# GpSimd makes 384 of the 1024 columns of one half-height product of each twist

## The diff under test

GpSimd gets, for each of the twelve twists, the last 384 columns of the second half-height product. It does them in two operations: it adds the offset to the lower 64 partitions of the tanh tile in place, and multiplies by the state into the upper 64 partitions of the `change` tile. VectorE makes the other 640 columns in one operation as before, and waits for GpSimd's part before the full-height step. The work that GpSimd has in this stage is put in a new order: the copies of `spread` come ahead of the second `kept` copy, and each of the last two squares comes between two shares.

```diff
+    ext_in, lifted, shared = sem("ext_in"), sem("lifted"), sem("shared")
+    OWN_SHARE = T // 8 * 5
...
+        def share_of_twist(n, k):
+            z = n % 2
+            t, out = th[z][k][:, :, :].rearrange("p h t -> p (h t)"), state(2 * z + k)
+            if n < 2 and k == 0:
+                pool.wait_ge(offs, z + 1)
+            pool.wait_ge(squashed[z], squash_count(n, f"t{k}"))
+            if n > 0:
+                pool.wait_ge(twisted[1 - z], batch_count(n - 1, k))
+            low_half, cols = slice(0, P // 2), slice(OWN_SHARE, T)
+            pool.tensor_scalar(t[low_half, cols], t[low_half, cols], offset[low_half, 2 * z + k:2 * z + k + 1], None,
+                               ALU.add).then_inc(lifted, 1)
+            pool.wait_ge(lifted, 2 * n + k + 1)
+            pool.tensor_tensor(change[k].rearrange("p h t -> p (h t)")[P // 2:P, cols], t[low_half, cols], out[low_half, cols],
+                               ALU.mult).then_inc(shared, 1)
...
         pool.wait_ge(*attended["side_in"])
-        squares(0)
+        square_of(0, 0)
+        square_of(0, 1)
         pool.wait_ge(xs1_rdy, 1)
         pool.tensor_copy(kept[0], half(OWN, 0)).then_inc(saved, 1)
+        for b in range(2):
+            spread(pool, s, b)
         pool.wait_ge(side_act, act_count("xt31"))
         pool.tensor_copy(kept[1], half(OWN, 1)).then_inc(saved, 1)
-        for b in range(2):
-            spread(pool, s, b)
-        squares(1)
+        share_of_twist(0, 0)
+        for n in range(2, ROUNDS):
+            share_of_twist(n - 2, 1)
+            if n in (3, 4):
+                pool.wait_ge(shared, 2 * (n - 2) + 2)
+                square_of(1, n - 3)
+            share_of_twist(n - 1, 0)
+        share_of_twist(ROUNDS - 2, 1)
+        share_of_twist(ROUNDS - 1, 0)
+        share_of_twist(ROUNDS - 1, 1)
+        pool.wait_ge(shared, 2 * ROUNDS)
...
             low_half, high_half = slice(0, P // 2), slice(P // 2, P)
-            for dst, src in ((low_half, high_half), (high_half, low_half)):
-                ins = nc.vector.scalar_tensor_tensor(moved[dst, :], t[src, :], offset[src, 2 * z + k:2 * z + k + 1],
-                                                     out[src, :], ALU.add, ALU.mult)
+            for dst, src, cols in ((low_half, high_half, slice(0, T)), (high_half, low_half, slice(0, OWN_SHARE))):
+                ins = nc.vector.scalar_tensor_tensor(moved[dst, cols], t[src, cols], offset[src, 2 * z + k:2 * z + k + 1],
+                                                     out[src, cols], ALU.add, ALU.mult)
             links.after(ins)
+            dve.wait_ge(shared, 2 * n + k + 1)
             nc.vector.scalar_tensor_tensor(out, moved, slope[:, 0:1], out, ALU.mult, ALU.add).then_inc(twisted[z], 1)
```

More of the change, by code:

```diff
@@ L1344, in middle @@
     xs1_rdy, saved, sq_rdy, peak_turned = (sem(x) for x in ("xs1_rdy", "saved", "sq_rdy", "peak_turned"))
-    ext_in = sem("ext_in")
+    ext_in, lifted, shared = sem("ext_in"), sem("lifted"), sem("shared")
+    OWN_SHARE = T // 8 * 5
     stored = [s[f"stored1{hf}"] for hf in range(2)]
@@ L1401, in pool_part, with square_of @@
     def pool_part(pool):
[L1402 to L1406, removed]
+        def square_of(hf, z):
+            pool.wait_ge(side_act, act_count(f"{'qk'[z]}3{hf}"))
+            high = parts[hf][:, z, 0, :].bitcast(F32)
+            pool.tensor_tensor(square[hf][:, z, :], high, high, ALU.mult).then_inc(sq_rdy, 1)
+        def share_of_twist(n, k):
[12 more added lines that the diff above has]
+                               ALU.mult).then_inc(shared, 1)
         pool.wait_ge(*attended["pv_done"])
         pool.wait_ge(*attended["side_in"])
-        squares(0)
+        square_of(0, 0)
+        square_of(0, 1)
         pool.wait_ge(xs1_rdy, 1)
         pool.tensor_copy(kept[0], half(OWN, 0)).then_inc(saved, 1)
+        for b in range(2):
+            spread(pool, s, b)
         pool.wait_ge(side_act, act_count("xt31"))
         pool.tensor_copy(kept[1], half(OWN, 1)).then_inc(saved, 1)
-        for b in range(2):
-            spread(pool, s, b)
-        squares(1)
+        share_of_twist(0, 0)
[9 more added lines that the diff above has]
+        pool.wait_ge(shared, 2 * ROUNDS)
     def act_part(act):
```

## The program it belongs to

```python
for _ in range(3):
    tf = sigmoid(gelu(gelu(gelu(out @ w1 + b1) @ w2 + b2) @ w3 + b3) @ w4 + b4)   # one number per token
    coupling = 0.1 + adaptive_range * (0.7 * gf + 0.3 * tf - 0.5) * 2.0
    o_r, o_i, p_r, p_i = split(out, 4, axis=-1)
    out = out + coupling * concatenate([p_r, -p_i, -o_r, o_i], axis=-1)           # the twist
```

## The kernel as it stood

| what | value |
|---|---|
| median of three runs | 891.39 us (890.6 to 891.73) |
| profiled execution, its own time | 893.24 us |
| span of the profile | 891.5 us |
| mean granted TensorE clock | 0.982 |
| busy in the span | ScalarE 831.3, TensorE 784.3, VectorE 399.2, GpSimd 218.6 us |
| busy in the 61 us from 552 to 613 us | VectorE 53.84, TensorE 52.55, ScalarE 45.50, GpSimd 14.86 us |

### Its profile

The page is one execution under the profiler, slowest core; times in us unless marked ns, Lnnn a source line. Parts: engine busy times, 40 slices in busy tenths (PEclk is TensorE's granted clock), DMA queues, the critical chain, the costliest instruction groups (busy, mean ns, idle before and its releaser), DMA issues.

```text
span 891.5 us, 22254 instructions
## 1 busy us (share of the span) xinstructions
PE 784.3 (88%) x9422; PEld 307.2 (34%) x9422; DVE 399.2 (45%) x862; ACT 831.3 (93%) x929; POOL 218.6 (25%) x260
## 2 busy tenths in 40 slices
PE   3949999899999999999999999997888888878876
PEld 2412434233343334333343433223333333323322
DVE  7820163544547652667437487995121121121122
ACT  7759999999999999999999996769999999999996
POOL 2201120121202040202303022203343344334343
PEclk9969999999999999999999999998999999999999
DMA  7882020020200300202000017000202112022000
GB/s 186 283 286 45 2 76 3 6 72 3 77 26 25 124 2 2 101 25 94 32 3 24 26 50 216 24 25 1 76 2 88 51 39 88 20 69 89 13 1 25
DMA packets 31949, 53.46 MB, mean 60 GB/s; under 512 B 5480, under 2 KB 16360, under 8 KB 31848
## 3 DMA queue, kind: packets, MB, share of 16 engines
q1 hardware_dynamic: 31848, 52.01, 18.5%
HBM read 31.29 MB, written 20.71 MB: 58 GB/s over the span
## 4 chain that ended last, share of the span: by engine, by line
PE 69%; ACT 19%; issue 3%; DVE 3%; ACTq 0%; DVEq 0%
PE c_ps L1214 26%; PE c_ps L1199 13%; ACT c_ring L1894 11%; PE c_ps L112 10%; PE c_ps L2086 9%; PE c_ps L2047 7%; ACT c_ring L1001 5%; PE c_ps L1619 2%; DVE early L1564 1%; PE c_ps L1634 1%; PE c_ps L1626 1%; ACT xs L1901 1%; ACT c_ring L1422 1%; DVE y L1567 1%; ACT ext L1006 0%
## 5 line engine op out<-in xcount | busy, mean ns | idle before, releaser
L1001 ACT ACTIVATE c_ring<-c_ps 128x1024 f32<-128x1024 f32 x512 | 473.8, 1035 | 10.9 <-PE c_ps L1199 10.5
L1894 ACT ACTIVATE c_ring<-c_ps 128x1024 f32<-128x1024 f32 x288 | 268.7, 1050 | 7.1 <-PE c_ps L2047 6.0
L1214 PE MATMUL c_ps<-c_ring,vt 128*18 128x256 f32 (+1 forms) x3072 | 273.0, 459 | 0.0
L1199 PE MATMUL c_ps<-q_st,k_st 32*128 32x512 f32 x1024 | 131.5, 502 | 28.2 <-ACT c_ring L1001 22.9
L2086 PE MATMUL c_ps<-c_ring,vt 128*18 128x256 f32 (+3 forms) x1856 | 152.8, 437 | 1.2 <-DVE ext L1953 0.3
L1919 POOL TENSOR_SCALAR_AFFINE_SELECT c_ring<-c_ring 128x512 f32<-128x512 f32 x128 | 87.1, 700 | 186.2 <-ACT c_ring L1894 186.2
L2047 PE MATMUL c_ps<-q_st,k_st 32*128 32x512 f32 (+3 forms) x768 | 79.6, 418 | 46.2 <-ACT c_ring L1894 45.6
L1214 PEld LDWEIGHTS c_ps<-c_ring,vt 128*18 128x18 f32 x3072 | 65.4, 97 | 144.2 <-issue 104.3
L1199 PEld LDWEIGHTS c_ps<-q_st,k_st 32*128 32x128 f32 x1024 | 50.8, 184 | 144.9 <-ACT c_ring L1001 135.7
L1027 POOL TENSOR_TENSOR early<-early 128x512 f32<-128x512 f32 x32 | 38.4, 1199 | 179.4 <-DVE early L1138 179.4
L2047 PEld LDWEIGHTS c_ps<-q_st,k_st 32*128 32x128 f32 x768 | 38.6, 185 | 108.4 <-ACT c_ring L1894 95.5
(11 more groups left out here) (238 smaller groups left out, 729.1 us busy)
## 6 DMA issues: line engine op xcount, KB each, us to landing
q_st<-q_hl SPq DMA_DIRECT2D x48, 256.0 KB
k_st<-k_hl SPq DMA_DIRECT2D x48, 256.0 KB
q_hl<-parts SPq DMA_DIRECT2D x12, 512.0 KB, 4.1
k_hl<-parts SPq DMA_DIRECT2D x12, 512.0 KB, 4.3
q_hl<-early SPq DMA_DIRECT2D x4, 512.0 KB, 4.9
k_hl<-early SPq DMA_DIRECT2D x4, 512.0 KB, 5.3
out_dram<-x SPq DMA_DIRECT2D x7, 256.0 KB, 4.5
x<-in_L_attn_x_dram SPq DMA_DIRECT2D x3, 512.0 KB, 5.5
```

Of the source, the lines that this page charges most:

```text
L1001: nc.scalar.activation(probs[t % RING][:, 2 * pair:2 * pair + 2, :], scores[unit % SLOTS][:, :, :], ACT.Exp).then_inc(expd, 1)
L1199: ins = nc.tensor.matmul(scores[(2 * t + i // 2) % SLOTS][:, i % 2, :], k_st[part, g, kt * P:(kt + 1) * P], q_st[part, g, qh * HALF:(qh + ...
L1214: ins = nc.tensor.matmul(o_ps[32 * h:32 * h + 2 * W9, c0:c1], vt[b % 2][:, kt, gp, h, W9 * gs:W9 * gs + 2 * W9], probs[t % RING][:, h, c0: ...
L1894: nc.scalar.activation(probs[t % RING][:, first:first + 2, :], scores[unit % SLOTS][:, :, :], ACT.Exp).then_inc(expd, 1)
```

## Forecast, written ahead of the run

No engine is full; a chain of waits through TensorE, ScalarE and VectorE's twists bounds the stage. Two pairs move the end between 0.9 us less and 1.3 more; with 0.4 for selects, about +0.5: 891.9 us, range 889.4 to 895.2.

## On the chip

The kernel now needs 0.69% more time.

The changed kernel takes 897.74 us (median of five runs, 896.99 to 899.12) where the kernel before takes 891.39 us: a ratio of 1.0069, with an interval of 1.0058 to 1.0081. It is 6.2 us slower, outside the range that was given.

The account below looks back on a forecast made before the run.

Parts of the forecast that it names:

- the slowdown of VectorE: Twists on the path: VectorE loses 0.3 to 0.7 us per pair by contention with GpSimd.
- the delay of the next attention: Start of the next attention: selects start later behind GpSimd's last share; 0.4 us allowed.
- the wait for GpSimd's share: First twist of a pair: GpSimd's two operations take 2.3 to 3.0 us, 0.2 to 0.9 us late.
- Four twists of twelve are on the path: Coupling networks: eight half-height products (10.3 us) and full-height steps (4.55 us) on the path mean four of twelve twists.
- Each twist takes 0.48 us off VectorE: Second product of each twist: 640 columns for 1024, 0.80 us for 1.28; 1.9 us over four twists.
- the one case that it had seen: VectorE's full-height step beside GpSimd's square took 1.96 us, 0.67 us more.
- the add (of the offset, 64 x 384): GpSimd's share of a twist: undisturbed 0.55 us, or more than 0.8 us if like the 128-column operation with scalar operands.
- its way to a slower end, at 895 us: High fixed add cost, first shares about 1 us late, selects held over 2 us, TensorE waiting for masks; slower 0.32.

## Review

### Why the prediction was wrong

The forecast was no difference, 891.9 us with a range up to 895.2; the time is 897.74 us, 6.2 us over the kernel before. The main cause is that GpSimd's add and multiply and VectorE's two-input operations slow each other when they run at the same time, so that the split saves nothing and GpSimd's share comes late. The loss lies in two places: the twists on the path, 3.2 us with the shares of rounds 0 to 4 alone (894.41 us), and the start of the next attention, which GpSimd's last shares hold up, 3.7 us with the shares of round 5 alone (895.14 us). In the twists the slowdown is shown by two kernels in which VectorE does all the products itself and waits for nothing: with an add and a multiply beside it the kernel takes 4.4 us more (895.91 us); with memsets of 0.95 us each in their place, which read no data, nothing more (891.66 us, ratio 0.9997). At the start of the attention the late share is shown, and how much of its lateness is this slowdown is an estimate. Two steps of the forecast carry the miss, the slowdown of VectorE (put at 0.3 to 0.7 us per pair, measured 1.03 us) and the delay of the next attention (put at 0.4 us, measured about 3 us); a third, the wait for GpSimd's share, was too small by less (0.2 to 0.9 us, measured 1.17 us).

- **Four twists of twelve are on the path.** Right. In the changed kernel the chain of waits passes through the same two pairs of twists (the twists of two batches, one behind the other), and each pair is longer, by 1.3 and 1.2 us.

- **Each twist takes 0.48 us off VectorE.** Slightly too much. The 640-column product takes 0.88 us with GpSimd idle, so 0.40 us is saved, 1.6 us on four twists.

- **VectorE pays 0.3 to 0.7 us per pair by contention.** Too little. In the first pair the products of the two twists take 2.41 and 2.94 us, where 1.28 + 0.88 = 2.16 us would do for each: 1.03 us for one pair, more than the 0.80 us that the split saves. The forecast had charged only the full-height step, by the one case that it had seen, a square beside that step. But GpSimd works for 2.34 + 0.99 + 2.32 + 1.19 us of the pair's 9.83 us (8.50 before), beside all four products of VectorE. The full-height step beside the square, from which the price was taken, lasts 1.95 us before and after, so it adds nothing.

- **GpSimd is 0.2 to 0.9 us late for the first twist of a pair.** The mechanism was right, the size too small: 1.17 us, twice on the path. The mis-sized term is the add (of the offset, 64 x 384), put at 0.55 us, or above 0.8 us. It takes 1.24 us with VectorE idle and 2.32 us when it starts together with VectorE's product of 1.28 us. The 0.55 us came from a select of 512 columns, another operation; the 128-column row with scalar operands at 798 ns was the better guide. Without the contention the share would be 1.24 + 1.00 us and a gap of 0.08 us, 2.32 us against VectorE's 2.16 us. So by this estimate most of the wait is contention too: it isn't a second cause. Adding up the first pair: 0.80 us saved, 1.03 us of slower products, 1.17 us of waiting is 1.40 us more, and the trace shows 1.33.

- **The selects of the next attention start later, 0.4 us allowed.** This step failed most. The start of the attention takes 14.23 us instead of 11.15, 3.1 us more. GpSimd's last share ends at 611.20 us, so the first select (the masking of the exponentials) starts 6.82 us after the first exponential instead of 2.01 us. While TensorE waits 1.95 us for the first mask it makes no scores either, and ScalarE, whose exponentials set the pace there, idles 2.72 and 1.58 us instead of 0.70 and 0.69. Of the 3.1 us about 2.2 us lie ahead of TensorE's first product with the masked tile, and about 0.9 us behind it, where TensorE is at half clock until past 616 us (before: until past 612 us). The forecast named late selects as its way to a slower end, at 895 us, with the right mechanism, but left them out of the sum. GpSimd's idle row before the first select, 23.3 us, had told that it was free when the attention began; after the change it had four operations of 7.3 us to make from 603.65 us on, 2.31 + 1.00 + 2.32 + 1.66. At their times with VectorE idle they would be 4.5 us, and by this estimate, with the gaps between them and a select of 1.1 us, the first select would be over at about 609.6 us, before TensorE's scores end at 610.48 us; so here too the contention would be what turns a late helper into a wait. No run showed that part by itself.

- **The reordered copies and squares.** The forecast put no price on them, and they have none that shows: with GpSimd's new order alone and no shares the kernel takes 891.99 us, ratio 1.0001.

The page "SBUF — State Buffer" of the Trainium skill, section "Who interferes with whom", says that a VectorE instruction with two inputs in that memory contends with a GpSimd instruction that reads it, and not with one that only writes. By that rule the memsets cost nothing, and the runs agree: products of 1.28 us beside memsets, 1.51 to 1.70 us on average beside the operations that read. The same page, section "SBUF: two separate sides", says that the shared pair is an exclusive lock: whichever starts first has it for the whole instruction, and the other fully blocks. The trace agrees with that only in part. Starting together, the product stays at 1.28 us and the add grows from 1.24 to 2.32 us, by 1.08 us; but the product of 0.88 us behind it runs beside the add's rest in 1.03 to 1.13 us, though a full block would hold it up for the whole rest of the add, 1.04 us. And where GpSimd's multiply starts 0.03 us behind VectorE's full-height step, the multiply keeps its 0.99 us and the step grows from 1.28 to 2.11 us.

### What to carry to other kernels

Before work goes from VectorE to GpSimd, look whether both will read at the same time: an engine that is idle is no free capacity when it slows the one that it relieves. Here 0.40 us saved per twist cost 0.5 us in slower products and, once per pair on the path, 1.17 us of waiting; memsets in the place of the share cost nothing. And ask what the helping engine does next: GpSimd's idle time ahead of the selects was slack for the start of the next stage, and its last share used it up.

### What was not expected of the hardware

- VectorE's and GpSimd's reading operations slow each other, but not by a fixed factor. GpSimd's add of 64 x 384 takes 1.24 us when it starts 0.04 us or more ahead of VectorE's product, which then takes up to 1.61 us, and 2.31 to 2.34 us when it starts together with it or just behind it, and the product keeps 1.28 us. Who starts first is not all of it: GpSimd's multiply keeps 0.99 us though it starts 0.03 us behind VectorE's full-height step, and the step takes 2.11 us.
- A memset of 64 x 1024 on GpSimd (0.95 us) leaves VectorE's product at 1.28 us.
- GpSimd's add of one scalar operand is slower than its multiply of two tiles: 1.24 against 1.00 us for 384 columns.
- TensorE's clock is at half (1.2 GHz) for some microseconds around the end of the networks in every kernel here, and at full (2.4 GHz) again by 614 us in the kernel before and by 618 us in the changed one. Of the 3.1 us that the start of the attention lost, 0.9 us lie behind the wait for the mask. A clock that stays low costs this much without any such wait: in the kernel in which VectorE waits for each share ahead of its products, and GpSimd has none in the last round, TensorE waits for no mask, the clock is at half from 612 to 620 us, and the start of the attention takes 12.40 us instead of 11.15. Why the clock returns later there and in the changed kernel was not tested.
